# A decoder layer: the order of weight splits, heads and small loads at three stage starts

## The edit

In both output stages the first tile's weight parts are split ahead of the chunk of heads that goes with them. In cross attention the context is issued ahead of the three small loads (two norm weights and the key bias), and ScalarE and VectorE split the first half of the weights before they wait for the context or the norm weights. In the cross output the first tile's heads are issued ahead of the router's weights and the clearing of a table, and the turning of the router's weights moves behind the first tile's products.

```diff
         def _(sp):
-            if cross:
+            def load_small():
                 for n in range(2):
                     sp.dma_start(nw_sb[:, n:n + 1], ...).then_inc(small_in, 16)
                 sp.dma_start(bk_sb[:, :], biases[0].partition_broadcast(P)).then_inc(small_in, 16)
...
                 for part in range(C_PARTS):
                     load_context(0, part)
+                load_small()
...
-            weights_split = 0
-            act.wait_ge(kw_ready, 1)
+            weights_split = PER_BLOCK if cross else 0
+            split_weights(0, weights_split)
+            if not cross:
+                act.wait_ge(kw_ready, 1)
...
+                        if cross and kind == "kT" and isinstance(j, int) and j == 0:
+                            act.wait_ge(kw_ready, 1)
...
+            weights_split = PER_BLOCK if cross else 0
+            split_weights(0, weights_split)
             if cross:
                 dve.wait_ge(small_in, 48)
...
-            weights_split = 0
             dve.wait_ge(kw_ready, 1)
...
     def split_order():
         for c in range(CHUNKS):
-            yield "h", c
             for k in range(CHUNK // W_PART):
                 yield "w", c * CHUNK // W_PART + k
+            yield "h", c
...
         def _(sp):
+            for c in range(CHUNKS):
+                sp.dma_start(h_raw[:, c, :, :], heads[:, c * CHUNK:(c + 1) * CHUNK, 0:P]).then_inc(h_in[c], 16)
             sp.dma_start(router_raw, w_router).then_inc(router_in, 16)
...
-                for c in range(CHUNKS):
+                for c in range(CHUNKS if n > 0 else 0):
                     wait(sp, lo_ready, CHUNKS * (n - 1) + c + 1)
...
             for c in range(CHUNKS):
-                split_heads(0, c)
                 for h in range(c * CHUNK, (c + 1) * CHUNK, W_PART):
...
                     act.activation(w_hi[:, h:h + W_PART, :], ...).then_inc(w_hi_ready, 1)
-            act.wait_ge(router_full, 1)
-            act.activation(router[:, :, :], ...).then_inc(router_ready, 1)
+                split_heads(0, c)
...
+                if n == 1:
+                    act.wait_ge(router_full, 1)
+                    act.activation(router[:, :, :], ...).then_inc(router_ready, 1)
...
                 last.then_inc(acc_full, 1)
+                if n == 0:
+                    turn_router()
                 if n > 0:
                     route_tile(n - 1)
...
             for c in range(CHUNKS):
-                split_heads(0, c)
                 for h in range(c * CHUNK, (c + 1) * CHUNK, W_PART):
...
                     dve.tensor_tensor(w_lo[:, part, :], ..., ALU.subtract).then_inc(w_lo_ready, 1)
+                split_heads(0, c)
```

More of the change, by code:

```diff
@@ L692, in _ @@
             root = float(np.sqrt(HEAD_DIM))
[L693 to L698, removed]
             if keys_even > keys:
@@ L708, in split_weights @@
                                       ALU.subtract).then_inc(w_lo_ready, 1)
-            weights_split = 0
+            weights_split = PER_BLOCK if cross else 0
+            split_weights(0, weights_split)
+            if cross:
+                dve.wait_ge(small_in, 48)
+                dve.scalar_tensor_tensor(kw[:, :], nw_sb[:, 0:1], root, nw_sb[:, 1:2], ALU.mult,
+                                         ALU.mult).then_inc(kw_ready, 1)
+            else:
+                dve.memset(kw[:, :], root).then_inc(kw_ready, 1)
             dve.wait_ge(kw_ready, 1)
@@ L1845, in _ @@
                                    ACT.Copy).then_inc(w_hi_ready, 1)
-            act.wait_ge(router_full, 1)
-            act.activation(router[:, :, :], route[:, 0:MODEL_TILES * EXPERTS].rearrange("p (m e) -> p m e", e=EXPERTS),
-                           ACT.Copy).then_inc(router_ready, 1)
+                split_heads(0, c)
             def store(n):
@@ L1867, in _ @@
                         keep_turned(n - 2)
+                if n == 1:
+                    act.wait_ge(router_full, 1)
+                    act.activation(router[:, :, :],
+                                   route[:, 0:MODEL_TILES * EXPERTS].rearrange("p (m e) -> p m e", e=EXPERTS),
+                                   ACT.Copy).then_inc(router_ready, 1)
             for n in range(TILES - 2, TILES):
@@ L1875, in _, with turn_router @@
         def _(pe):
[L1876 to L1880, removed]
+            def turn_router():
+                pe.wait_ge(router_in, 16)
+                for m in range(MODEL_TILES):
+                    last = pe.transpose(route[:, m * EXPERTS:(m + 1) * EXPERTS],
+                                        normed[0:EXPERTS, BUFS - 1, m * P:(m + 1) * P],
+                                        consts.ident[0:EXPERTS, 0:EXPERTS])
+                last.then_inc(router_full, 1)
             def turn_tile(n):
```

## What the kernel has to compute

```python
x = _layernorm(x + _L0_attn_ref(x, Wq, Wk, Wv, Wo))
x = _layernorm(x + _L0_xattn_ref(x, ctx, mask, Wq, bq, Wk, bk, Wv, bv, Wo, qn_w, kn_w))
x = _layernorm(x + _L0_ffn_ref(x, w_gate_router, w_gate_proj, w_up_proj, w_down_proj))
...
k = (encoder_hidden_states @ Wk + bk)          # cross attention
k = _rmsnorm(k, kn_w)
...
return out @ Wo                                # output projection
...
scores = jnp.einsum('bsd,ed->bse', x, w_gate_router)
topk_scores, topk_idx = jax.lax.top_k(scores, TOP_K)
```

## The kernel as it stood

| | us |
|---|---|
| median of three runs | 3427.12 (3420.35 to 3427.79) |
| the profiled execution, its span | 3421.13, 3419.4 |
| TensorE busy | 3157.9 (92%) |
| VectorE, ScalarE, GpSimd busy | 1809.6, 1815.8, 1636.8 |
| first product of the self output, first of its second tile | 778.65, 797.98 |
| first product of cross attention | 1431.63 |
| first product of the cross output | 2723.48 |
| experts' gate weights issued in the cross output | 2731.26 |

### Its profile

One profiled execution on the slowest core, in us unless ns is written; L12 is line 12 of the kernel. 1 busy time (PEld: TensorE's weight loads), 2 busy tenths in 40 slices (PEclk: granted clock), 3 DMA queues, 4 the chain that ended last, 5 costly groups with the idle time before them and its releaser, 6 DMA issues. The chain is left out here.

```text
span 3419.4 us, 59623 instructions
## 1 busy us (share of the span) xinstructions
PE 3157.9 (92%) x17411; PEld 2679.6 (78%) x17411; DVE 1809.6 (53%) x3349; ACT 1815.8 (53%) x6563; POOL 1636.8 (48%) x1898
## 2 busy tenths in 40 slices
PE   8999999988999999699999999999999899968990
PEld 6888888876888888578888888888888778857870
DVE  4333333325444444367777677777677655553436
ACT  5666666654343434356666666666666522223442
POOL 3555556541222222266667666667666422224442
PEclk9999999978999999899999999999999899989995
DMA  3322222215645454463333333333333255523338
GB/s 121 88 60 67 62 65 67 63 51 200 179 146 158 145 158 141 111 172 82 80 80 88 80 80 80 80 89 84 77 77 85 67 177 127 124 74 112 122 112 313
DMA packets 596663, 371.26 MB, mean 109 GB/s; under 512 B 305033, under 2 KB 549488, under 8 KB 596094
## 3 DMA queue, kind: packets, MB, share of 16 engines
q1 hardware_dynamic: 578494, 325.89, 34.5%
q0 software_dynamic: 10784, 29.95, 2.7%
q10 hardware_dynamic: 7200, 13.11, 1.0%
HBM read 215.95 MB, written 139.79 MB: 104 GB/s over the span
## 5 line engine op out<-in xcount | busy, mean ns | idle before, releaser
L801 POOL TENSOR_TENSOR cross_p<-cross_p,cross_inv_sum 100x722 f32<-100x722 f32 x256 | 356.4, 1392 | 20.1
L53 PE MATMUL cross_work<-cross_w_hi,cross_c_hi 128*128 128x512 f32 (+1 forms) x768 | 315.5, 411 | 21.6 <-DVE cross_w_lo L707 21.6
L660 ACT ACTIVATE cross_p<-cross_p,cross_neg_max 100x361 f32<-100x361 f32 x512 | 300.5, 591 | 58.3 <-DVE cross_neg_max L755 58.3
L798 POOL TENSOR_TENSOR cross_inv_sum<-cross_row_sum,neg_one 100x2 f32<-100x2 f32 x256 | 178.6, 697 | 313.3 <-ACT cross_p L660 313.3
L55 PE MATMUL cross_work<-cross_w_hi,cross_c_lo 128*128 128x512 f32 (+1 forms) x768 | 303.7, 395 | 0.0
L54 PE MATMUL cross_work<-cross_w_lo,cross_c_hi 128*128 128x512 f32 (+1 forms) x768 | 302.3, 394 | 0.0
L763 DVE TENSOR_TENSOR cross_pT_lo<-cross_turn,cross_pT_hi 128x400 fp32r<-128x400 f32 (+1 forms) x384 | 216.3, 570 | 133.1 <-ACT cross_pT_hi L674 123.6
L751 DVE SCALAR_TENSOR_TENSOR cross_p<-cross_scores,cross_q_norms,cross_mask 100x361 f32<-100x361 f32 x512 | 277.7, 584 | 0.1
L1499 ACT ACTIVATE self_out_square<-self_out_q_tok 128x128 f32<-128x128 f32 x400 | 119.0, 298 | 295.7 <-DVE self_out_q_tok L1640 295.7
L674 ACT ACTIVATE cross_pT_hi<-cross_turn 128x400 fp32r<-128x400 f32 (+1 forms) x384 | 188.7, 499 | 142.5 <-PE cross_turn L570 142.3
L53 PE MATMUL self_work<-self_w_hi,self_x_hi 128*128 128x512 f32 x600 | 249.6, 416 | 13.9 <-DVE self_w_lo L1254 13.9
(11 more groups left out here) (259 smaller groups left out, 9867.0 us busy)
## 6 DMA issues: line engine op xcount, KB each, us to landing
heads<-self_o SPq DMA_DIRECT2D x128, 200.0 KB, 2.5
self_out_h_raw<-heads SPq DMA_DIRECT2D x100, 256.0 KB, 3.9
queries_hi<-self_out_qT_hi SPq DMA_DIRECT2D x100, 256.0 KB, 2.3
queries_lo<-self_out_qT_lo SPq DMA_DIRECT2D x100, 256.0 KB, 2.8
cross_q_hi<-queries_hi SPq DMA_DIRECT2D x128, 200.0 KB
cross_q_lo<-queries_lo SPq DMA_DIRECT2D x128, 200.0 KB
heads<-cross_o SPq DMA_DIRECT2D x128, 200.0 KB, 2.6
cross_out_h_raw<-heads SPq DMA_DIRECT2D x100, 256.0 KB, 4.3
```

Of the source, the lines that this page charges most:

```text
L53: pe.matmul(out, sh, mh, start=first, stop=False)
L660: last = act.activation(p_sb[0:SEQ, g % P_BUFS, h, :], p_sb[0:SEQ, g % P_BUFS, h, :], ACT.Exp, bias=neg_max[0:SEQ, g % P_BUFS, h:h + 1], a ...
L798: pool.tensor_tensor(inv_sum[0:SEQ, g % P_BUFS, here], row_sum[0:SEQ, g % P_BUFS, here], neg_one[0:SEQ, 0:len(heads)], ALU.pow).then_inc(i ...
L801: pool.tensor_tensor(p_sb[0:SEQ, g % P_BUFS, here, :], p_sb[0:SEQ, g % P_BUFS, here, :], inv_sum[0:SEQ, g % P_BUFS, here].unsqueeze(2).to_ ...
```

## Forecast, written ahead of the run

TensorE was taken to bound the kernel, busy 92% of the span, so only its idle time at three stage starts counted. Self output 0, cross attention -4.2 and cross output -1.2 gave -5.4 us: 3421.5 us, range 3414.5 to 3426.5.

## On the chip

Run time stayed within half a per cent, down by 0.24%.

| kernel | median us (runs) | against before |
|---|---|---|
| before | 3424.19 (16) | |
| the change | 3415.76 (16) | 0.9976, 95% interval 0.9968 to 0.9984 |

That is 8.4 us less, 5.5 to 11.0 by the interval (0.0016 and 0.0032 of 3424). The three runs that stood ahead of the prediction had a median of 3427.12; over 16 runs it came to 3424.19. The profiled execution of the change spans 3415.8 us, that of before 3419.4 us. TensorE is busy 3158.6 us after and 3157.9 us before: no work was taken away, only waits.

What follows compares the result with a forecast made beforehand.

Steps and rivals of the forecast that it cites:

- a change within 0.2%: Whole kernel: the time stays within 0.2% of the kernel before; chance 0.58.
- one that is faster by more: Whole kernel: the time falls by over 0.2%; chance 0.38.
- its term of 4.2: Cross attention's start: TensorE starts when GpSimd's work ends, about 1427.9 instead of 1431.63; 4.2 us less in the sum.
- the 1.2 us of the cross output: Cross output: the split releasing the experts' weights, queued ahead of the third tile's heads, ends sooner; 1.2 us less.
- the transfer: Cross attention's start: the context may also travel faster alone, making the saving nearer 4.5 us than 3.7.
- The earlier start of cross attention reaches the end: Cross attention: the chain of normalising keys follows unchanged, so the saving of 4.2 us reaches the end.
- Self output: nothing, as the second tile waits for the query weights: Self output: first product about 1.5 us earlier, but the second tile waits for queued query weights; 0 us, at worst 1 lost.
- the prediction's own terms, 3 - 2.35 = 0.65: Cross output: VectorE starts 3 us sooner, but two weight splits of 2.35 us stand ahead; about 1 us left.
- The step that failed: Cross output: the earlier release of the experts' weights and third tile's heads shortens the total, 1.2 us in the sum.

## Review

### Why the prediction was right, and where it was not

The forecast was 5.4 us less, 3421.5 us; measured were 8.4 us less, 3415.76 us. The direction was right and the size too small, and a change within 0.2% was taken for likelier than one that is faster by more, where the ratio was 0.9976. The forecast level was reckoned from a median of three runs, 3427.12 us (less 5.4 it is 3421.7, not 3421.5), which 16 runs put at 3424.19. That the forecast saving of 5.4 us and the 5.3 us found in the traces nearly agree is luck: cross attention's start brought 1.1 us more than its term of 4.2, and the 1.2 us of the cross output did not arrive.

The main cause is the start of cross attention, where TensorE's first product comes 5.3 us sooner. With that part alone the kernel took 3414.75 us (0.9971 of before, 0.9962 to 0.9981), and with the two output stages' parts alone 3423.27 us (0.9999, 0.9990 to 1.0008).

Point by point:

- *Cross attention: TensorE will start at the end of GpSimd's work on the context, 4.2 us sooner.* The mechanism held, the size was low. TensorE started 0.15 us after GpSimd's end, and the first product came 7.83 us after the stage's first issue instead of 13.11, 5.3 us sooner. Of this, 1.34 us come from issuing the context first, 1.63 us from its shorter way from issue to first use (3.42 us instead of 5.05), and 2.30 us from TensorE's wait behind GpSimd's end (0.15 us instead of 2.45). The mis-sized term is the transfer: it was given at most 0.8 us, and 0.5 in the sum. From its issue to its first use the context took 3.42, 3.10 and 3.09 us in the three kernels that issue it first, and 4.86 to 5.13 us in the five that issue it behind the two norm weights and the key bias: 1.8 us more in the mean, on top of its later issue. One of the three loads was small only by name: the key bias, spread to 128 partitions, is a transfer of 256 KB, beside 361 KB for each part of the context, and landed 4.5 us after its issue, while the norm weights are 0.5 KB each. That it is the key bias that held the context up is argued; no run moved it alone. With the loads' order alone the start came 3.1 us sooner, with the early split alone 2.2 us.
- *The earlier start of cross attention reaches the end.* The whole stage took 1293.6 us in the mean of the two kernels with both orders (1294.47 and 1292.78) and 1298.9 us in the mean of four without either (1298.41, 1299.16, 1298.12 and 1299.84): 5.3 us. Kernels with the same code in this stage differ by up to 1.7 us, and within that nothing was lost behind the start.
- *Self output: nothing, as the second tile waits for the query weights.* The traces bear this out. With that part alone the first product came 4.57 us after the stage's first issue instead of 5.78, the second tile's first product 25.45 us after it instead of 25.11, and the time was 0.9994 of before (0.9985 to 1.0003).
- *Cross output: the experts' loads are released about 1 us sooner, so 1.2 us are gained.* The release held: VectorE started 3.1 us sooner (1.12 us after the stage's first issue instead of 4.23), and the experts' first gate weights were issued 13.58 us after that issue instead of 14.33 (2727.53 - 2713.95, 2731.26 - 2716.93). These 0.75 us are nearer to the prediction's own terms, 3 - 2.35 = 0.65, than to the 1.2 in its sum. The third tile's heads came 29.26 us after the first issue in the mean of the three kernels with that part, 30.45 us in the mean of the five without: 1.2 us, as in the sum, but that agreement is partly luck. The five lie between 29.67 and 31.22, and they go with the time from the first to the last issue of the six expert loads ahead of these heads: 2.5 to 2.8 us in three of them, 3.4 and 3.8 us in the other two. In the three kernels with the part it was 2.6 to 2.8 us, and against the three of like issue time (29.94 us in the mean) the heads came 0.7 us sooner, about as much as the release.

  The step that failed is that this reaches the end. TensorE's first product moved by more than the heads (4.27 us after the first issue instead of 6.55), and in the mean it waited longer for them: 1.97 us in those three, 1.19 us in the five. Behind the wait the granted clock was at its lower level for some microseconds in all three, and in one of the five: over the 5.5 us from the restart it was 0.69, 0.69, 0.51 and 0.69 in the mean in these four, and 1.00 in the other four. The 24th product of the restart then came 7.88, 7.86, 9.47 and 7.87 us after the restart, against 6.32 to 6.34 us in the other four, so the lower clock cost 1.5 to 3.1 us.

  From the restart to the experts it took 314.7 us in the mean of the three, against 312.8 of the five: 1.9 us more, which is more than the heads brought. With the cross output's part alone the time was 0.9996 of before (0.9987 to 1.0005). That the longer wait lets the clock fall is argued from these eight profiles and not shown: a wait of 1.46 us was followed by a fall and one of 1.65 us was not, and between the kernel before and the whole change the wait went from 1.60 to 1.48 us, so its length alone does not decide.

What stays open: the traces place 5.3 us, in cross attention. The timings put the whole change at 5.5 to 11.0 us, and cross attention's part alone at 6.5 to 13.0 us (0.0019 and 0.0038 of 3425). The profiles can't show all of it, as some of the executions profiled lay off their medians: with the whole change it took 3417.52 us and with cross attention's part alone 3418.89 us, 1.8 and 4.1 us above the medians, and that of the kernel before took 3421.13 us, 3.1 us below. Stages that no edit touched differ between profiles too (the self output's first issue came 770.34 to 773.68 us into the span). One trail is the clock: averaged over their runs, the granted clock was 0.9628 with the whole change and 0.9633 with cross attention's part alone, against 0.9615 and 0.9617 in the two sets of runs of the kernel before, and within each kernel's runs the longer times mostly go with the lower clock. TensorE's idle time at the start of cross attention, at 0.50, is 5.3 us shorter, which by itself raises the mean by some 0.0007 (an estimate: 5.3 times 0.46, over 3420). What raised it further, and whether that gave the rest, is not shown.

### What to carry to other kernels

At the start of a stage, issue first the transfer that the longest chain hangs on, and let engines do what needs no new data, such as splitting weights that have long landed, while it travels; the rows needed later can follow, if their waits move to where they are used. Count a row that is spread over the partitions by the bytes that land, here 256 KB for the key bias. Before an earlier start is counted, look for the next wait behind it, and at the pace behind that wait: in the self output the wait for the query weights took the whole gain, and in the cross output the traces show 1.5 to 3.1 us lost to the lower clock behind the wait for the heads. On overlapping work with a transfer, the Trainium skill's page "DMA: Bandwidth & Descriptors" says in its section "Rules for kernel authors": issue a transfer early, compute, and wait for it late. The traces agree, with a start of cross attention 2.2 us sooner for the split that went under the transfer.

### What the runs showed of the hardware

Three loads of single rows ahead on the same queue cost more than the 1.34 us of their issue. The context was used 4.86 to 5.13 us after its own issue in the five kernels that issue it behind two norm weights (0.5 KB each) and a key bias spread to 128 partitions (256 KB), and 3.09 to 3.42 us in the three that issue it first. Which of the three loads costs it is not shown; the key bias is the likely one by its size.

TensorE's clock may fall after a short wait. In the cross output, behind waits of 1.46, 1.48, 2.07 and 2.35 us its products came 0.43 us apart for some microseconds (behind the one of 1.48 us only from the fifth product on), and behind waits of 1.60, 1.65, 0.57 and 0.67 us they kept 0.23 us. The granted clock fell to 1.2 GHz in the one case, with 0.51 to 0.69 of full speed in the mean of 5.5 us, and stayed at 2.4 GHz in the other, with 1.00. The Trainium skill's page "TensorE: Matmul & The Clock Gate", section "Part 1: The HAM clock gate", names these two levels and says that the moment of the switch from the lower to the higher varies from run to run. On the levels the traces agree, with 0.43 and 0.23 us from product to product; one profile of each kernel cannot show how much the moment varies.
